# Two quantized convolutions with batch norm on 8 cores: six small loads moved from ScalarE's DMA queue to the head of SyncE's

**Profiler page.** One profiled execution on the slowest core, in us unless ns is written; L12 is line 12 of the kernel. 1 busy time (PEld: TensorE's weight loads), 2 busy tenths in 40 slices (PEclk: granted clock), 3 DMA queues, 4 the chain that ended last, 5 costly groups with the idle time before them and its releaser, 6 DMA issues.

```text
span 594.3 us, 10888 instructions; the slowest of 8 cores (590.1 to 594.3 us)
## 1 busy us (share of the span) xinstructions
PE 398.6 (67%) x4314; PEld 302.4 (51%) x4314; DVE 509.1 (86%) x836; ACT 277.3 (47%) x382; POOL 280.9 (47%) x268
## 2 busy tenths in 40 slices
PE   0000000000699999999999999999999997898620
PEld 0000000000268787778878777887877665565410
DVE  1099998776979999999999999999999986787475
ACT  0000000000047666675766667576666485676445
POOL 4000000000069998999999899999989500000000
PEclk9999999999999999999999999999999999999965
DMA  8999999999705999999999983000000399999988
GB/s 248 319 334 348 342 337 336 341 339 337 271 1 210 249 312 330 314 339 310 331 301 335 312 309 129 1 2 1 1 2 2 74 278 332 332 336 337 331 309 313
DMA packets 18482, 148.34 MB, mean 250 GB/s; under 512 B 2176, under 2 KB 3712, under 8 KB 8064
## 3 DMA queue, kind: packets, MB, share of 16 engines
q1 hardware_dynamic: 17568, 146.26, 74.9%
q10 hardware_dynamic: 864, 1.39, 0.9%
HBM read 113.92 MB, written 33.72 MB: 248 GB/s over the span
## 4 chain that ended last, share of the span: by engine, by line
PE 58%; DMA 22%; DVE 14%; ACT 3%; issue 2%; SPq 0%; POOL 0%; ACTq 0%; DVEq 0%
PE psum L524 22%; PE psum L476 15%; DMA ring<-x 11%; DVE ring L711 9%; PE psum L474 8%; PE psum L558 7%; DMA ring<-y_spill 7%; DMA ring<-gamma_rows 4%; PE psum L506 4%; ACT ring L649 2%; PE psum L512 2%; PE psum L456 1%; ACT q L640 1%; DVE taps_and_x L917 1%; SPq L338 0%
## 5 line engine op out<-in xcount | busy, mean ns | idle before, releaser
L415 POOL TENSOR_TENSOR ring<-ring 128x392 f32<-128x392 f32 (+1 forms) x128 | 182.8, 1428 | 29.8 <-ACT ring L618 25.6
L591 ACT ACTIVATE q<-ring,numbers 128x1680 uint16<-128x1680 f32 (+1 forms) x62 | 106.6, 1719 | 120.0 <-DVE numbers L754 120.0
L524 PE MATMUL psum<-q,taps_and_x 128*128 128x196 f16 x1512 | 153.6, 249 | 0.1
L396 POOL TENSOR_TENSOR ring<-q 128x420 f16<-128x420 f16 (+1 forms) x65 | 59.7, 918 | 161.2 <-DVE q L777 161.2
L524 PEld LDWEIGHTS psum<-q,taps_and_x 128*128 128x128 f16 x1512 | 132.9, 96 | 0.3 <-DVE by_image L785 0.3
L792 DVE BATCH_NORM_STATS2 ring<-ring 128x6 f32<-128x392 f32 x252 | 129.2, 551 | 0.1
L785 DVE CUSTOM_DVE_ANT_1 ring<-psum,ring 128x784 f32<-128x784 f32 x128 | 122.4, 956 | 2.6 <-POOL ring L415 2.5
L613 ACT COPY ring<-psum 128x392 f32<-128x392 f32 x128 | 62.2, 486 | 103.7 <-PE psum L476 99.8
L711 DVE TENSOR_REDUCE ring<-ring 128x1 f32<-128x3136 f32 x29 | 97.7, 3412 | 14.9 <-DMA ring<-x 14.9
L456 PE MATMUL psum<-w_t 128*128 128x384 f16 x92 | 19.3, 354 | 110.3 <-DVE ring L748 109.9
L476 PE MATMUL psum<-u,taps_and_x 128*128 128x392 f16 x256 | 86.2, 337 | 0.2 <-DVE u L766 0.2
(11 more groups left out here) (105 smaller groups left out, 308.6 us busy)
## 6 DMA issues: line engine op xcount, KB each, us to landing
ring<-x SPq DMA_DIRECT2D x46, 1568.0 KB, 36.2
y_spill<-ring SPq DMA_DIRECT2D x17, 1568.0 KB, 16.3
ring<-y_spill SPq DMA_DIRECT2D x15, 1568.0 KB, 26.3
ring<-x SPq DMA_DIRECT2D x12, 392.0 KB, 24.7
ring<-x_own SPq DMA_DIRECT2D x3, 1568.0 KB, 40.1
out<-ring SPq DMA_DIRECT2D x12, 392.0 KB, 4.6
ring<-y_spill SPq DMA_DIRECT2D x2, 784.0 KB, 7.7
ring<-w ACTq DMA_DIRECT2D x2, 576.0 KB, 22.2
```

The lines of the kernel that those rows point to most:

```text
L415: nc.gpsimd.tensor_tensor(here[:, 0:2 * rows].rearrange("p (r k) n -> p r k n", k=2), here[:, 2:4].rearrange("p (r k) n -> p r k n", r=1). ...
L524: mm = pe.matmul(bank, w1_t[:, ODD_ROW * row + 5 * k + weight, :], rows(c, row + 2 * k)[:, :, AT_COL[at_col]:AT_COL[at_col] + W2], start=( ...
L591: nc.scalar.activation(pixels(p, lo, hi), pixels_in(p, lo, hi), ACT.Identity, bias=v("raised"), scale=v("x_steps")).then_inc(q_ready, 1)
```

**Starting point.**

| | before |
|---|---|
| median of 3 runs | 593.96 us (593.36 to 594.04) |
| profiled execution, span of the slowest core | 594.3 us (590.1 to 594.3) |
| busy share PE / DVE / ACT / POOL | 67% / 86% / 47% / 47% |
| SyncE's DMA queue (q1) | 17568 packets, 146.26 MB, 74.9% of 16 engines |
| ScalarE's DMA queue (q10) | 864 packets, 1.39 MB, 0.9% of 16 engines |
| mean granted TensorE clock | 0.976 to 0.979 of full speed |

**Task.**

```python
def quant(x, bits=8):                      # one step for the whole tensor
    n = float(2 ** (bits - 1) - 1)
    s = jnp.max(jnp.abs(x)) + 1e-12
    return jnp.round(x / s * n) / n * s

def qconv(x, w):                           # 3x3, stride 1, padding 1
    return conv(quant(x), quant(w))

def bn(x, gamma, beta):                    # mean and variance over (batch, height, width)
    return (x - mean) * rsqrt(var + 1e-5) * gamma + beta

# x: (32, 128, 56, 56) f32; w1, w2: (128, 128, 3, 3)
out = relu(bn(qconv(x, w1), gamma1, beta1))
out = bn(qconv(out, w2), gamma2, beta2)
return relu(out + x)
```

**Patch.** The six loads of w1, the identity matrix, the parameters, the rows of gamma, w2 and the core's own part of w2 were issued by ScalarE's queue, while SyncE's queue began with image 0 of x. Now SyncE issues all six and then image 0. The identity matrix and the parameters have also changed places.

```diff
         @block.sync
         def _(sp):
-
+            sp.dma_start(w_raw, w1).then_inc(w_loaded[0], 16)
+            sp.dma_start(ident, diagonal).then_inc(ident_loaded, 16)
+            sp.dma_start(pars[:], par).then_inc(par_loaded[0], 16)
+            sp.dma_start(sign_rows, gamma1_rows).then_inc(par_loaded[1], 16)
+            sp.dma_start(w2_raw, w2.rearrange("p t o -> p (t o)")).then_inc(w_loaded[1], 16)
+            sp.dma_start(w_own, w2_own).then_inc(w_loaded[2], 16)
             for a in range(B):
                 j = a % SLOTS
                 if a >= SLOTS:
@@
         @block.scalar
         def _(act):
-            act.dma_start(w_raw, w1).then_inc(w_loaded[0], 16)
-            act.dma_start(pars[:], par).then_inc(par_loaded[0], 16)
-            act.dma_start(ident, diagonal).then_inc(ident_loaded, 16)
-            act.dma_start(sign_rows, gamma1_rows).then_inc(par_loaded[1], 16)
-            act.dma_start(w2_raw, w2.rearrange("p t o -> p (t o)")).then_inc(w_loaded[1], 16)
-            act.dma_start(w_own, w2_own).then_inc(w_loaded[2], 16)
             act.wait_ge(w_rate, 1)
```

**Effect.** Change in run time: +0.39%.

The changed kernel took 596.41 us (median of 4, 596.30 to 596.84) beside 593.66 us of the kernel before (593.34 to 594.04): ratio 1.0039, 95% interval 1.0027 to 1.0050, so 1.6 to 3.0 us slower. Repeated twice later, each time beside the kernel before, it took 594.99 us (ratio 1.0015, 1.0005 to 1.0026) and 594.59 us (1.0017, 1.0008 to 1.0026). It is slower every time: by 1.4 and 0.9 us between the medians of the two longer series, by 2.7 us in the first.

A forecast was written before the change was run, and what follows sets the result against it. The prediction took the DMA engines to bound the stage reading x, until about 161 us. Idle engines +0.8 and a single queue -0.5 made +0.3 us on 593.96 us: 594.2 us, 8 times in 10 between 592.7 and 595.7 us.

The forecast's parts named there:

- The sum: Stage that reads x for its largest magnitude: +0.8 us idle engines, -0.5 us from a single queue, about +0.3 us.
- what VectorE gains is slack: Stage reading x: weights land some 20 us earlier, but VectorE catches up by 92 us anyway, so the end stays.
- where a loss would come from: Start of x: first issue 3.9 us later behind six issues; three small loads fill little, 0.5 to 1 us idle.
- the 0.5 us that was to come back from a single queue: 10 to 20 us: 317 instead of 341 GB/s while both queues were served, 0.7 us; part may come back.
- that the loss ends with the idle time: Stage reading x: only the engines' idle time is charged; the same bytes then pass the same full engines.
- The other term of the sum, 0.8 us for idle engines: Start of x: DMA engines idle while small loads are issued ahead of it, estimated 0.5 to 1 us, summed as +0.8.

**Why the prediction was wrong.**

The prediction forecast 594.2 us, 0.3 us more than before, with a range up to 595.7 us. The first series gave 596.41 us, outside the range and 2.7 us more than before; two longer ones gave 594.99 and 594.59 us, 1.4 and 0.9 us more and inside it. The sum leaned the right way and was too small every time.

**The main cause.** The kernel's first stage waits for 51 MB of x through DMA engines that are full from about 4 us on (a mean busy share of 0.99 between 4 and 10 us with two queues). In the changed kernel three small loads (identity matrix, parameters, rows of gamma, 130 KB in all) stand in SyncE's queue between w1 and w2, ahead of x. SyncE issues one load per 0.47 us there, 2 KB like 576 KB, so little is queued while the small ones are issued. With nothing altered but w2 moved up to stand behind w1, so that 1152 KB were in the queue before the small loads, the time was 593.62 us, ratio 0.9997 (0.9989 to 1.0006) to the kernel before: the loss was gone whole, on the same single queue and with x issued no earlier (4.0 us against 3.5 us). With image 0 issued ahead of the six loads it was 593.66 us, gone too. So the order of the loads on the one queue is what costs. That it costs by leaving too little work in the queue fits the times of every run, but only a part of the loss can be seen as idle engines, as told below.

**Right: what VectorE gains is slack.** The prediction said that the weights would land earlier and that nothing would come of it. The range of w1 was begun at 4.95 us instead of 12.73 us, and the first reduction over x at 16.0 us instead of 29.9 us. Nothing came of it at the end, since VectorE reduces an image in 3.4 us and the engines bring one only every 4.7 us (1.6 MB at 341 GB/s); its wait for x grew from 14.9 to 35.6 us.

**Right in kind: where a loss would come from.** The prediction put x's first issue 3.9 us later, by the time that ScalarE had taken for the six loads, and named the three small loads as what leaves the engines idle, for 0.5 to 1 us. x's first issue moved by 2.8 us (3.51 against 0.74 us). The difference isn't one between the two engines: ScalarE took 1.24 us to issue the rows of gamma in the kernel before, beside the large loads of x, and 0.45 us when x was held back:

```profile
2.14 1.24 ACTq L574 DMA_DIRECT2D ring<-gamma_rows  x1
...
2.10 0.45 ACTq L575 DMA_DIRECT2D ring<-gamma_rows  x1
```

What x's wait costs grows once the weights no longer cover it, as two kernels with both queues kept show: with x first issued at 3.6 us the loss was 0.7 us (ratio 1.0012, 1.0001 to 1.0022), at 6.3 us, well behind the last weights, 2.5 us (1.0042, 1.0030 to 1.0055), so 1.8 us for 2.7 us more of waiting.

**Wrong: the 0.5 us that was to come back from a single queue.** The prediction read 317 GB/s between 10 and 20 us, against 341 GB/s later, as a price of serving two queues. With one queue the rate there is no nearer to 341 GB/s: in means of the cores it was 321 GB/s in the changed kernel, though the last of the six loads had landed by about 11 us, and 317 GB/s with two queues in the kernel that differs from the one before only in the order of two small loads. So the start of x is slow with either; why wasn't tried. Kernels on one queue whose first loads were large were level with the kernel before (ratio 1.0004, 0.9995 to 1.0013, and 0.9997, 0.9989 to 1.0006): no gain is seen, though the two intervals leave room for one of 0.3 and of 0.7 us. The Trainium skill says in "DMA: Bandwidth & Descriptors", section "Issuing engines are not separate DMA queues", that loads issued from several engines run on the same 16 DMA engines, and that a second issuer saves only the time to initiate them. By that rule the trace agrees: the single queue with large loads first moved 306 GB/s over the first 40 us and the two queues 304 GB/s.

**Wrong: that the loss ends with the idle time.** The other term of the sum, 0.8 us for idle engines, took it that from then on the engines run at the old rate. Two traces of one chip show otherwise, the changed kernel (594.99 us) and the one with the large loads first (593.62 us). By 10 us the engines had been busy 0.4 us less in the changed kernel (share 0.76 against 0.80) and had moved 0.10 MB less (212 against 222 GB/s), which is 0.3 us at 343 GB/s. By 40 us it was 0.22 MB, and by 100 us 0.38 MB (324 against 328 GB/s), 1.1 us at 343 GB/s, at a share of 1.00 in both from 40 us on. x's step, the quantization step that needs all of x, came 1.4 us later (164.89 against 163.51 us), and the time was 1.4 us longer. So the engines' idle time itself, 0.4 us, was a little below what the prediction put it at (0.5 to 1 us), and the larger part of the loss came behind it, as a lower rate that the sum had at nothing. Nor does the idle time alone put the kernels in order: the changed kernel with its last load put back on ScalarE's queue and the one with image 0 issued first had the same share over the first 10 us, 0.78, and the one lost 1.1 us and the other nothing. The kernel with x held back to 6.3 us shows the same against the one with two small loads reordered, on another chip: 0.7 MB less by 100 us, or 2.0 us, and a step 2.1 us later. From x's step on the first convolution takes a fixed time: the square root behind it was reached 307.7 us later on every core of every kernel, so the delay is passed on in full.

**What stays open.** Why a late start leaves a rate that is 0.6 to 0.9% lower between 40 and 100 us was not tried, and so it isn't shown either that the order of the loads acts through idle engines alone. Nor is it explained why the first series lost 2.7 us where the later ones lost 1.4 and 0.9 us. Its trace has the surplus in the same stage: x's step at 165.96 us in the mean, 1.1 and 1.5 us behind the later traces of the changed kernel. A fixed cost of the unused ScalarE queue outside the cores' spans was suspected and is ruled out, for the time stood 1.7 to 1.9 us over the longest span in every kernel, also with both queues in use. Single traces scatter as much as the effect: the kernel before, in its traced execution some 2 us longer than its timed ones, showed 301 GB/s over 40 us and 341 GB/s between 40 and 100 us, no more than the changed kernel in its later traces. So the bytes are consistent with the cause, but it is the times of the reordered kernels that show it.

**What to carry to other kernels.**

Where the DMA engines bound a stage, what mattered at its start in these runs wasn't how early each small load arrived but that a large transfer was in the queue ahead of the small ones: put large loads first, and let small ones be issued in their shadow. Here a second issuing queue did the same job, by saving issue time, and no gain in bandwidth came from it. Before weights are hurried, see in the chain of waits whether the engine that needs them catches up with the bounding stream anyway; here it did by 92 us, so their earlier arrival was worth nothing that could be seen, and a start of the stream that nothing covered cost about two thirds of its delay (1.8 us for 2.7 us).

**What the runs showed of the hardware.**

- SyncE issued a load in 0.37 to 0.43 us, each 0.42 to 0.47 us behind the last, while the engines had little queued, the same for 2 KB and for 576 KB. Behind large loads an issue could take longer: 1.26 us for the parameters with image 0 ahead, 1.02 us with both large weights ahead.
- A VectorE memset of 2600 f32 elements a partition took 2.23 us.
- Loads on ScalarE's queue beside x landed far later than loads ahead of x: in the kernel before, w1 11.9 us after its issue and the rows of gamma 26 us. In the changed kernel, at the head of SyncE's queue, w1 landed after 4 to 5 us, and all six within 8 us of their issue.
